# Attention values as transposed products in four column tiles, with the inverse of the denominators on ScalarE

**Profiler page.** One profiled execution on the slowest core, in us unless ns is written; L12 is line 12 of the kernel. 1 busy time (PEld: TensorE's weight loads), 2 busy tenths in 40 slices (PEclk: granted clock), 3 DMA queues, 4 the chain that ended last, 5 costly groups with the idle time before them and its releaser, 6 DMA issues.

```text
span 280.7 us, 7550 instructions
## 1 busy us (share of the span) xinstructions
PE 202.3 (72%) x2381; PEld 166.5 (59%) x2382; DVE 196.0 (70%) x707; ACT 129.0 (46%) x322; POOL 172.1 (61%) x253
## 2 busy tenths in 40 slices
PE   0678799888969896988758899999999996000000
PEld 0436469768967794976427778888888885000000
DVE  7488914836595969745898998876788786775322
ACT  1333266467738535442331567767767775000000
POOL 6729810354090377777867757744777777777760
PEclk9979959999999998999995999999999999555555
DMA  3999989990000011111154568758878765333220
GB/s 92 324 399 282 290 259 290 355 361 4 2 0 0 1 49 56 49 42 51 40 181 139 167 191 265 239 170 290 260 240 262 234 230 192 102 89 89 61 75 9
DMA packets 28584, 45.12 MB, mean 161 GB/s; under 512 B 4763, under 2 KB 10127, under 8 KB 28559
## 3 DMA queue, kind: packets, MB, share of 16 engines
q1 hardware_dynamic: 23599, 36.24, 40.3%
q0 software_dynamic: 4096, 8.40, 10.2%
q10 hardware_dynamic: 864, 0.16, 0.3%
HBM read 22.77 MB, written 22.02 MB: 160 GB/s over the span
## 4 chain that ended last, share of the span: by engine, by line
POOL 26%; DVE 24%; PE 23%; issue 12%; DMA 5%; ACT 4%; DVEq 1%; SPq 1%; POOLq 0%; ACTq 0%
POOL PT L649 11%; POOL qs L649 10%; PE psO L1401 7%; POOL sorted_rows L550 5%; DVE mx L890 4%; DMA PT<-in_L_xcond_Wo_dram 2%; DVE OH L955 2%; DVE PT L1237 2%; PE psA L1336 2%; PE psM L1422 2%; PE psA L1344 2%; PE psB L1381 2%; PE psA L1358 1%; PE psA L1345 1%; DVE tidx L942 1%
## 5 line engine op out<-in xcount | busy, mean ns | idle before, releaser
L550 POOL DMA_INDIRECT sorted_rows<-xn_sb,slots x64 | 63.8, 996 | 25.7 <-issue 18.0
L1237 DVE COPY PT<-keys_sb 128x128 f32 x256 | 44.2, 244 | 11.1 <-issue 9.7
L1401 PEld LDWEIGHTS psO<-Vb,PT 128*128 128x128 f32 x320 | 40.0, 192 | 2.5 <-DVE a_sb L910 1.3
L1401 PE MATMUL psO<-Vb,PT 128*128 128x128 f32 x320 | 41.1, 276 | 0.4 <-DVE a_sb L910 0.4
L1560 PE MATMUL psB<-PT 128*64 128x64 f32 x512 | 39.0, 231 | 1.3 <-DVE PT L1237 1.3
L649 POOL DMA_INDIRECT PT<-result_rows,slots x32 | 30.4, 950 | 15.3 <-issue 9.4
L1561 PE MATMUL psB<-PT 128*64 128x64 f32 x512 | 39.5, 233 | 0.0
L1560 PEld LDWEIGHTS psB<-PT 128*64 128x64 f32 x512 | 34.4, 143 | 6.6 <-issue 6.4
L649 POOL DMA_INDIRECT qs<-result_rows,slots x32 | 30.7, 959 | 9.8 <-issue 9.8
L1561 PEld LDWEIGHTS psB<-PT 128*64 128x64 f32 x512 | 35.0, 143 | 0.2 <-issue 0.2
L890 DVE TENSOR_REDUCE mx<-psA 128x8 f32<-128x616 f32 x32 | 24.5, 796 | 14.3 <-PE psA L1358 14.3
(11 more groups left out here) (205 smaller groups left out, 453.0 us busy)
## 6 DMA issues: line engine op xcount, KB each, us to landing
sorted_rows<-zero SPq DMA_DIRECT2D x32, 256.0 KB, 3.8
result_rows<-Vb SPq DMA_DIRECT2D x32, 256.0 KB
PT<-sorted_rows SPq DMA_DIRECT2D x16, 256.0 KB
Ks<-sorted_rows SPq DMA_DIRECT2D x16, 256.0 KB
sorted_rows<-xn_sb,slots POOLq DMA_INDIRECT x64, 2.2
out_dram<-xn SPq DMA_DIRECT2D x16, 64.0 KB, 1.8
x_sb<-in_x_dram SPq DMA_DIRECT2D x1, 768.0 KB, 8.4
PT<-result_rows,slots POOLq DMA_INDIRECT x32
```

Of the source, the lines that this page charges most:

```text
L550: g.indirect_dma_start(out=xs[:, :], out_offset=bass.IndirectOffsetOnAxis(ap=slots[:, j:j + 1], axis=0), in_=xn2_sb[:, j // TOPK, :], in_o ...
L1237: ins = v.tensor_copy(ke[k][:, (h * CH + j) * P:(h * CH + j + 1) * P], keys_sb[:, bass.ds(es[j], 1), :].rearrange("p a d -> p (a d)"))
L1401: ins = t_.matmul(psO[:, t * P:(t + 1) * P].rearrange("p (a c) -> p a c", c=PC), PT[0][:, v, t * P:(t + 1) * P], cols, start=(j == 0 and t ...
```

**Old kernel.**

| what | value |
|---|---|
| time, median of 3 (lowest to highest) | 279.0 us (278.28 to 282.65) |
| the profiled execution's own time | 282.44 us |
| its span | 280.7 us |
| TensorE busy | 202.3 us, 72% |
| VectorE busy | 196.0 us, 70% |
| ScalarE busy | 129.0 us, 46% |
| GpSimd busy | 172.1 us, 61% |
| granted TensorE clock, mean | 0.891 of full speed |
| chain that ended last, by engine | GpSimd 26%, VectorE 24%, TensorE 23%, issue 12%, DMA 5%, ScalarE 4% |

**Task.**

```python
x = x + cross_attention(layernorm(x), ctx, ctx, tau, delta, ...)   # 4 batches of 512 rows, 128 wide; 77 keys, 16 heads of 8
    scores = einsum('blhe,bshe->bhls', qh, kh) * tau + delta
    a = softmax(scores / sqrt(8))
    out = einsum('bhls,bshd->blhd', a, vh) @ Wo.T + bo
x = x + ffn(layernorm(x))                                          # 64 experts, 4 for each row
    sel = sigmoid(xf @ expert_sel.T); sel_val, sel_idx = top_k(sel, 4)
    h = einsum('nd,kde->nke', xf, keys)
    out = einsum('nke,kev->nv', relu(h) * gates, values)
```

**Modification.** Each chunk's exponentials are now the moving operand, and the values of a head group, masked by head, are a stationary operand of 32 columns; the four groups write to four quarters of the partitions of one PSUM bank. So the numerators come out already transposed. The denominators are separate products of the same kind, with the head masks spread to 32 columns (`heads`). The 80 products of a batch become 12 and 12. The four transposes and the copy of a batch fall away (`turn_a`, `copy_aT`). The inverse is exp(-ln(d)) on ScalarE, then a Newton step on VectorE, three passes over 512 columns with the multiplication of the numerators. The transposed maxima move to another PSUM bank. VectorE's order is new: the experts of batches 0 and 1 are chosen, with their one-hot rows, within the maxima of the period after the batch's own, and the slot numbers of batch 0 are worked out before the residual of batch 1.

```diff
-        Vx = [sb(f"Vb{k}", [P, NU * OC + PC - VC]) for k in range(2)]
-        Vb = [z[:, 0:NU * OC].rearrange("p (v c) -> p v c", c=OC) for z in Vx]
+        Vx = [sb(f"Vb{k}", [P, CH * P]) for k in range(2)]
+        Vb = [z[:, 0:3 * D].rearrange("p (c g k) -> p c g k", c=3, g=NG) for z in Vx]
+        heads = sb("heads", [P, 4, HR])
...
-        rd = [sb(f"rd{p}", [P, 2 * T, HG]) for p in range(2)]
-        a_sb = sb("a_sb", [P, 2 * T, 2, HR])
+        rden = sb("rden", [P, L])
...
-        mTp = psM[:, 0:256].bitcast(BF16)
-        ops = psO[:].rearrange("p (a c) -> p a c", c=PC)
+        mTp = psA[:, 1, 0:256].bitcast(BF16)
+        dens = [psM[:], psM[:], psM[:], psA[:, 0]]
...
+                for c in range(2):
+                    g.tensor_tensor(vb[:, c].rearrange("p g (h e) -> p g h e", h=HG),
+                                    vt[:, b, c].rearrange("p (g h e) -> p g h e", g=NG, h=HG),
+                                    vmask[:, c:c + 1, :].rearrange("p a h -> p a h ()").broadcast_to([P, NG, HG, E]), ALU.mult)
+                for a in range(2):
+                    ins = g.tensor_tensor(vb[:, 2, 2 * a:2 * a + 2].rearrange("p g (h e) -> p g h e", h=HG),
+                                          vt[:, b, 2, 64 * a:64 * a + 64].rearrange("p (g h e) -> p g h e", g=2, h=HG),
+                                          vmask[:, 2 + a:3 + a, :].rearrange("p a h -> p a h ()").broadcast_to([P, 2, HG, E]),
+                                          ALU.mult)
                 ins.then_inc(vb_set, 1)
...
+            g.tensor_copy(heads[:].rearrange("p m (h e) -> p (m h) e", h=HG),
+                          vmask[:].rearrange("p m h -> p (m h) ()").broadcast_to([P, 4 * HG, E])).then_inc(den_set, 1)
...
+            take_slots(0)
+            scatter(2)
             rstd2(1)
-            take_slots(0)
             scatter(len(scatters))
...
-            def copy_aT(n):
-
-                act.wait_ge(aT_ps, n + 1)
-                if n:
-                    act.wait_ge(y_ps, n)
-                a.copy(aT[:], psO[:]).then_inc(aT_sb, 1)
+            def invert(n):
+
+                act.wait_ge(o_ps, n + 1)
+                if n:
+                    act.wait_ge(att_done, n)
+                a.activation(rden[:], dens[n], ACT.Ln).then_inc(lden_done, 1)
+                act.wait_ge(lden_done, n + 1)
+                a.activation(rden[:], rden[:], ACT.Exp, scale=-1.0).then_inc(rden_done, 1)
...
+                if n:
+                    invert(n - 1)
                 if more:
...
-                late = 2 * (n == 2)
-                exps(n, k, 2, 4 + late)
+                exps(n, k, 2, 4)
                 if 0 < n < B - 1:
                     norm2(n - 1)
-                exps(n, k, 4 + late, 6 + late)
+                exps(n, k, 4, 6)
                 if 0 < n < B - 1:
                     copy_xn2T(n - 1)
-                exps(n, k, 6 + late, 7 + late)
+                exps(n, k, 6, 7)
                 if 0 < n < B - 1:
                     exp_logits(n - 1)
-                exps(n, k, 7 + late, 9)
+                exps(n, k, 7, 9)
                 if n + 2 < B:
                     norm1(n + 2)
                 exps(n, k, 9, NU)
             norm2(2)
-            copy_aT(3)
+            invert(3)
...
-            def normalise(n, p):
-
-                dve.wait_ge(o_ps, 2 * n + p + 1)
-                v.reciprocal(rd[p][:], ops[:, :, HR:VC]).then_inc(rden_done, 1)
-                dve.wait_ge(rden_done, 2 * n + p + 1)
-                v.tensor_tensor(a_sb[:, :, p, :].rearrange("p a (h e) -> p a h e", h=HG),
-                                ops[:, :, 0:HR].rearrange("p a (h e) -> p a h e", h=HG),
-                                rd[p][:].rearrange("p a h -> p a h ()").broadcast_to([P, 2 * T, HG, E]),
-                                ALU.mult).then_inc(att_done, 1)
+            def normalise(n):
+
+                dve.wait_ge(rden_done, n + 1)
+                if 0 < n < B - 1:
+                    dve.wait_ge(lg_ps, n)
+                v.tensor_tensor(aT[:], dens[n], rden[:], ALU.mult).then_inc(check_done, 1)
+                dve.wait_ge(check_done, 2 * n + 1)
+                v.scalar_tensor_tensor(out=rden[:], in0=aT[:], scalar=-2.0, in1=rden[:], op0=ALU.add, op1=ALU.mult
+                                       ).then_inc(check_done, 1)
+                dve.wait_ge(check_done, 2 * n + 2)
+                v.scalar_tensor_tensor(out=aT[:], in0=psO[:], scalar=-1.0, in1=rden[:], op0=ALU.mult, op1=ALU.mult
+                                       ).then_inc(att_done, 1)
...
-            normalise(0, 0)
             norm1_stats(3)
             maxima(1, 1, 4, 2 * T)
             split_max(1, 1)
 
-            normalise(0, 1)
+            normalise(0)
             low_q(2)
             residual(0)
             norm2_stats(0)
             maxima(2, 0, 0, 4)
-            normalise(1, 0)
-            maxima(2, 0, 4, 6)
             choose(0)
-            maxima(2, 0, 6, 2 * T)
+            maxima(2, 0, 4, 5)
+            one_hot(0)
+            maxima(2, 0, 5, 2 * T)
             split_max(2, 0)
 
-            one_hot(0)
-            normalise(1, 1)
+            normalise(1)
             route_copy(0)
             route_counts(0)
             low_q(3)
             route_tiles(0)
             route_bases(0)
+            route_places(0)
+            route_number(0)
             residual(1)
             norm2_stats(1)
-            route_places(0)
-            maxima(3, 1, 0, 1)
-            route_products(0, 0)
-            route_products(0, 1)
-            maxima(3, 1, 1, 2)
-            route_sums(0, 0)
-            route_sums(0, 1)
-            route_slots(0)
-            maxima(3, 1, 2, 5)
-            normalise(2, 0)
+            maxima(3, 1, 0, 4)
             keep_gates(0)
+            choose(1)
+            maxima(3, 1, 4, 5)
+            one_hot(1)
             maxima(3, 1, 5, 2 * T)
             split_max(3, 1)
 
-            choose(1)
-            one_hot(1)
-            normalise(2, 1)
+            normalise(2)
             route_copy(1)
             route_counts(1)
             route_tiles(1)
...
             route_places(1)
             route_far(1)
             route_number(1)
-            normalise(3, 0)
             residual(2)
             norm2_stats(2)
             keep_gates(1)
             table(0)
-            normalise(3, 1)
+            normalise(3)
...
-            def attend(n, v):
-
-                p, j = v // UP, v % UP
-                if v == 0:
+            def rows_of(c, g):
+                return PT[0][:, c * NG + g if c < 2 else 2 * NG + g % 2, :]
+
+            def numerators(n, c):
+
+                if c == 0:
                     pe.wait_ge(vb_set, n + 1)
                     if n:
-                        pe.wait_ge(aT_sb, n)
-                if v == UP:
-                    pe.wait_ge(att_done, 2 * n + 1)
-                pe.wait_ge(exp_done, NU * n + v + 1)
-                vx = Vx[n % 2][:, v * OC:(v + 1) * OC]
-                cols = bass.AP(vx.tensor, vx.offset, [list(vx.ap[0]), [VC, 2], [1, PC]])
-                for t in range(T):
-                    ins = t_.matmul(psO[:, t * P:(t + 1) * P].rearrange("p (a c) -> p a c", c=PC),
-                                    PT[0][:, v, t * P:(t + 1) * P], cols,
-                                    start=(j == 0 and t == 0), stop=(j == UP - 1 and t == T - 1))
-                if j == UP - 1:
+                        pe.wait_ge(att_done, n)
+                pe.wait_ge(exp_done, NU * n + (NG * (c + 1) if c < 2 else NU))
+                for g in range(NG):
+                    t_.matmul(psO[HR * g:HR * (g + 1), :], Vb[n % 2][:, c, g, :], rows_of(c, g),
+                              start=(c == 0), stop=(c == 2))
+
+            def denominators(n, c):
+
+                if c == 0 and n == B - 1:
+                    pe.wait_ge(rt_done, n - 1)
+                elif c == 0 and n:
+                    pe.wait_ge(ex_done, n)
+                pe.wait_ge(exp_done, NU * n + (NG * (c + 1) if c < 2 else NU))
+                for g in range(NG):
+                    ins = t_.matmul(dens[n][HR * g:HR * (g + 1), :], heads[:, c if c < 2 else 2 + g // 2, :], rows_of(c, g),
+                                    start=(c == 0), stop=(c == 2))
+                if c == 2:
                     ins.then_inc(o_ps, 1)
...
-                if n:
-                    turn_a(n - 1)
-                else:
+                if not n:
                     keep_busy(0, 0, 0, 4)
                 scores(n, k, 0, 2)
+                if n:
+                    project_out(n - 1)
                 if more:
                     stack_q(n + 1, 1 - k)
-                if n:
-                    project_out(n - 1)
                 scores(n, k, 2, 3)
-                attend(n, 0)
-                turn = 4 if n == 2 else 2
+                turn = 2
                 for u in range(2 * T):
                     if more:
                         scores_for_max(n + 1, 1 - k, u)
```

(77 more changed lines are left out.)

**Outcome.** The kernel now needs 6.9% more time.

The change makes the kernel slower: 299.57 us median (297.12 to 301.44, 10 runs) against 282.29 us (278.28 to 283.25, 10 runs); the ratio is 1.069, 95% interval 1.0627 to 1.0752. The profiled execution has a span of 300.0 us (280.7 before) and a mean granted TensorE clock of 0.844 of full speed (0.891 before). The profiled execution took 301.7 us and counts as a slow one, but its clock lies within the 0.839 to 0.856 of the fast executions.

The account below looks back on a forecast made before the run. The prediction took GpSimd's scatters, waiting for the second batch's slots, to set the end, with VectorE taking over from TensorE after the first period. Terms of -2, +1 and +3 us put the end about 2 us later: 281 us, 8 in 10 between 272 and 291.

Parts of the forecast that it names:

- -2 us in the first attention period: First attention period: about 2 us of the 3.8 us a batch saved on TensorE shows, where VectorE has slack.
- +1 in the second: Second attention period: 1 us longer, as VectorE takes over and normalising costs 2.1 us instead of about 1.6.
- +3 in the third: Third attention period: VectorE's work, including choosing the second batch, plus waits make about 28 us instead of 25.6.
- The column tiles: TensorE value products: 24 tile products at 0.95 us per four, 5.7 us instead of 9.5, saving 3.8 us a batch.
- The table loads: ScalarE inverse: two 1.28 us loads each over three periods, 7.7 us more, 289 us; slower overall had chance 0.32.
- The order: VectorE, third period: choosing adds about 2.5 us searching and 2.0 us one-hot work; some 24 us of work in all.
- the late residual: VectorE, third period: the second batch's residual queues behind the first batch's routing, within that period's +3 us.
- That the end follows the second batch's slots: GpSimd's 64 scatters set the end; the second batch's slots, and so the end, come about 2 us later.

**Why the prediction was wrong.**

The forecast was 281 us with a range of 272 to 291, the sum of -2 us in the first attention period, +1 in the second and +3 in the third, on 279.0 us, the median of three runs. Measured were 299.57 us against 282.29, and the periods changed by -1.9, +5.9 and +8.2 us.

The main cause is two-fold, and both halves are shown: the new order of VectorE's work, and the table loads of the new inverse. With one table set loaded for both functions the changed kernel took 290.7 us, with the old order alone 288.2 us, and with both 280.22 us, a ratio to the kernel before of 1.0033.

One trace of each kernel shows where the time went (us; in brackets the difference to the kernel before; "slots" is when the slot numbers are written that a batch's scatters wait for; "both" is the old order and one table set):

| kernel | second period | third period | second batch's slots | from there to the last residual | span |
|---|---|---|---|---|---|
| before | 23.0 | 25.6 | 117.66 | 11.70 | 280.7 |
| changed | 28.9 | 33.8 | 131.29 (+13.6) | 16.40 | 300.0 (+19.3) |
| one table set | 25.4 | 30.6 | 121.88 (+4.2) | 13.71 | 287.7 (+7.0) |
| old order | 25.8 | 24.4 | 118.61 (+1.0) | 16.42 | 286.3 (+5.6) |
| both | 22.3 | 23.4 | 113.05 (-4.6) | 13.74 | 278.8 (-1.9) |
| one set, residual early | 26.0 | 28.2 | 122.06 (+4.4) | 13.72 | 288.3 (+7.6) |
| one set, choosing behind | 22.3 | 26.9 | 116.68 (-1.0) | 13.71 | 282.1 (+1.4) |

**The column tiles: right.** The forecast took 0.95 us for four tile products and 2 us of gain in the first period. The trace has 0.86 us for a row of four (rows start at 83.03 and 83.89 us), and the first period lost 1.9 us. How much of that is the tiles' own was not parted: the granted clock in that period is 0.86 before and 0.92 after. The Trainium skill ("TensorEngine Tiling (Array Packing)", When to Use Tiling) says that a stationary operand of 32 columns allows fourfold column tiling; the trace agrees, since one such product alone would read 512 columns in two passes, by estimate 8 x 0.118 = 0.95 us by the old products' rate.

**The table loads: a rival that came true, and it was priced too low.** The forecast set them aside as the strongest way to slower, 7.7 us for two loads in each of three periods. They happened in all four inverses. The load ahead of each logarithm costs nothing in the three period starts, since ScalarE makes it while it waits for the products (51.46 us, needed at 55.92); the one ahead of the exponential costs its 1.28 us. In the last inverse, which the forecast did not count, both loads stand in the open: 139.52 to 143.35 us from the first load to the end of the exponential, where two passes of 0.60 would do; the way from the second batch's slots to the last residual is 16.4 us with the loads and 13.7 without. That is five loads, 6.4 us, but the measured price was 8.9 us. In the second period the wait also lets TensorE idle for 2.36 us, and the granted clock then shows 0.81 between 56 and 65 us, 0.50 between 61 and 63, against 1.00 at the same place with one table set: part of the stretch ran at the lower of the two levels, 1.2 GHz, and the projection behind it took 1.91 us instead of 1.16. With the old order the loads cost 3.5 us in a period in which the clock fell and about 1 us in one in which it stayed at 1.00.

The Trainium skill ("ScalarE: Activation LUTs", What ACT_TABLE_LOAD costs) gives 1283 ns for the load and about 1380 ns more for a drain. The trace agrees with the load, 1283 ns, and shows no drain, so the measurement decides: the exponential starts 0.01 us after its load ends (57.83), and from the start of the logarithm to the end of the exponential it is 2.54 us with the load and 1.26 without, a difference of 1.28. The same page of the Trainium skill lists, under Table sets, one set that holds both functions; the loads placed automatically did not use it, and asking for it by hand did away with all eight.

**The order: the step that failed was to price a period by VectorE's busy time.** The forecast added choosing and one-hot rows to VectorE's work, found some 24 us and made that a period of about 28 us. Between 85 and 119 us VectorE was busy for only 20.6 of 34 us. What counts is that work with a late input now stood in the middle of its queue. Choosing needs the logits, and the logits need the residual, its layernorm, transposes and a product on four engines. Set between the fourth and the fifth maximum, choosing stops the maxima until the logits are there; TensorE's next scores wait for the maxima, the layernorm's transposes hold up scores in turn, and VectorE's waits for scores grew from 5.0 to 11.3 us.

With one table set, the kernel with the batches chosen behind the maxima again took 283.53 us, with only the residual ahead of the slot numbers again 288.77, with neither undone 290.7. By the traces choosing within the maxima costs 3.1 to 3.7 us in the second period and 3.8 to 4.8 in the third, and the late residual 2.4 to 3.5 in the third. In the second period nothing but choosing (from behind the sixth maximum to behind the fourth) and its one-hot rows was moved; in the third the layernorm's places on ScalarE and TensorE moved with them, and no run parts these two. Nor does one part the clock from the order: in the third period it is 0.75 in the changed kernel, 0.89 with one table set and 1.00 with both undone. The forecast had +1 us for the second period, with no price for choosing there; it had named the late residual for the third, but gave it the same 3 us as the rest.

**That the end follows the second batch's slots: right, but not at a fixed distance.** The slots came 13.6 us later, not 2, and the way from them to the last residual, for which the sum has no term, grew from 11.70 to 16.40 us; together that is 18.3 of the 19.3 us by which the span grew. In the table this way is 13.7 us in all four changed kernels with one table set and 16.4 in the two with eight loads. So of its 4.7 us the loads are 2.7; the other 2.0 are there without the loads too.

**Where the tiles' own gain went.** With old order and one table set the second batch's slots come 4.6 us earlier, and the time is the same. The timeline of that run, from the slots to the last residual:

```profile
113.05 0.18 DVE L1070 TENSOR_TENSOR slots<-srow,sloti 128x16 int32<-128x16 int32 x1
...
113.50 0.96 POOL L546 DMA_INDIRECT sorted_rows<-xn_sb,slots  x1 [1.27 <-DVE slots L1070]
...
114.92 1.04 PE L1395 MATMUL psA<-PT,heads 128*32 128x512 f32 x8
...
117.30 0.96 POOL L546 DMA_INDIRECT sorted_rows<-xn_sb,slots  x1 [0.30 <-issue]
118.27 1.06 POOL L518 TENSOR_TENSOR rs<-ve,mhalf 128x4 f32<-128x4 f32 x1
...
119.66 1.65 ACT L652 ACTIVATE xn_sb<-x_sb,nm,rs 128x128 f32<-128x128 f32 x4 [7.49 <-POOL nm L520]
...
121.21 0.57 ACT L707 ACTIVATE rden<-psA 128x512 f32<-128x512 f32 x1
...
121.81 0.63 ACT L709 ACTIVATE rden<-rden 128x512 f32<-128x512 f32 x1
...
122.48 0.69 DVE L897 TENSOR_TENSOR aT<-psA,rden 128x512 f32<-128x512 f32 x1 [5.91 <-ACT rden L709]
...
126.79 0.69 DVE L909 TENSOR_TENSOR x_sb<-psM,x_sb 128x512 f32<-128x512 f32 x1 [2.17 <-PE psM L1405]
```

The last products are there at 115.96 us (125.43 in the kernel before, where the chain to the last residual ran through them), but the inverse starts only at 121.21. It is ScalarE's now and stands behind the third batch's layernorm, for whose scale ScalarE waits 7.49 us; that scale is GpSimd's, and its power (118.27) stands behind four scatters of the second batch, which wait for the slots. So the last residual hangs on the slots, and the lead shrinks from 4.6 to 2.6 us there. In the measured time nothing is left: 280.22 us against 280.0 for the kernel before (its trace in the table is of an execution of 282.44 us, so the spans flatter the others by some 2 us). That ScalarE's order causes this is read from the timeline; no run with the inverse ahead of the layernorm was made.

**What to carry to other kernels.**

Before moving work forward in an engine's queue, ask when its input arrives and what stands behind it: a step that waits for a chain through four engines belongs behind the work that others wait for, even if the engine has room by its busy time. When two functions alternate on ScalarE, look for table loads in the profile; here loads of 1.28 us cost a period 3.5 us where TensorE's clock fell behind the wait. And when the end is followed from one event, as from the slots here, check the way from there to the end too: a new step on it moves the end even if the event stays.

**What the runs showed of the hardware.**

- The second load of each pair is as long as the first, 1283 ns, though both sets had been loaded before; a set that holds logarithm and exponential ended the loads without making either pass slower (0.60 and 0.63 us in both kernels).
- The loads' price went with TensorE's clock: 3.5 us in a period at a granted clock of 0.86, about 1 us in one at 1.00.
- Four 32-column tiles with four different moving operands ran together: a row of four over 512 columns took 0.86 us, where 0.95 us is the estimate for one alone.
